# Turning the keys of an attention layer with an ordinary matmul in place of TensorE's transpose mode

**Profile.** One profiled execution on the slowest core, in us unless ns is written; L12 is line 12 of the kernel. 1 busy time (PEld: TensorE's weight loads), 2 busy tenths in 40 slices (PEclk: granted clock), 3 DMA queues, 4 the chain that ended last, 5 costly groups with the idle time before them and its releaser, 6 DMA issues.

```text
span 1563.1 us, 23820 instructions
## 1 busy us (share of the span) xinstructions
PE 1152.6 (74%) x3593; PEld 583.7 (37%) x3594; DVE 1138.9 (73%) x3489; ACT 772.6 (49%) x2086; POOL 910.4 (58%) x966
## 2 busy tenths in 40 slices
PE   0014788788879978878877878889787978777775
PEld 0001333344434434434433433444344434343433
DVE  3816888777777777767777777677777777767766
ACT  2403455445545645645545545545454545445442
POOL 7533666647747737765756647647474647446420
PEclk9998555555555555655556556555555555555555
DMA  7871111411111111111111101102011202011110
GB/s 273 223 299 22 24 23 24 32 17 27 27 24 26 27 22 24 26 30 20 26 29 24 33 14 26 32 16 34 14 27 25 32 15 35 15 27 31 25 20 1
DMA packets 83746, 66.15 MB, mean 42 GB/s; under 512 B 60118, under 2 KB 66902, under 8 KB 82966
## 3 DMA queue, kind: packets, MB, share of 16 engines
q0 software_dynamic: 31232, 35.52, 12.7%
q1 hardware_dynamic: 51730, 24.05, 6.0%
q10 hardware_dynamic: 772, 6.47, 1.0%
HBM read 53.82 MB, written 18.04 MB: 46 GB/s over the span
## 4 chain that ended last, share of the span: by engine, by line
DVE 20%; PE 19%; issue 18%; POOL 13%; DMA 9%; DVEq 7%; ACT 4%; SPq 2%; ACTq 1%; POOLq 0%
POOL got L542 12%; PE p L772 8%; DMA got<-bank,stage 6%; PE p_t L766 5%; PE p L779 5%; DVE part L1187 4%; ACT neg L643 3%; DVE keys L1139 3%; DMA stage<-slot_rows 2%; DVE keys L1145 2%; DVEq L349 2%; DVE held L1194 1%; DVEq L1173 1%; DVE top L1113 1%; ACT prob L651 1%
## 5 line engine op out<-in xcount | busy, mean ns | idle before, releaser
L542 POOL DMA_INDIRECT got<-bank,stage x832 | 794.4, 955 | 529.1 <-issue 254.1
L772 PE MATMUL p<-keys_t,w_keys 128*81 128x512 f32 x480 | 459.2, 1059 | 36.0 <-ACT keys_t L619 35.3
L1157 DVE SCALAR_TENSOR_TENSOR hid<-neg,coslopes,p 81x512 f32<-81x512 f32 x480 | 292.1, 609 | 111.3 <-ACT neg L643 56.3
L766 PE MATMUL p_t<-ident,keys 128*128 128x128 f32 x960 | 252.9, 415 | 139.1 <-DVE keys L1145 138.9
L789 PEld LDWEIGHTS p_s<-w,hid 128*128 128x128 f32 x960 | 233.0, 305 | 276.6 <-issue 276.3
L779 PE MATMUL p<-hid,w 81*64 81x256 f32 x960 | 254.5, 628 | 12.2 <-DVE hid L1157 11.9
L643 ACT ACTIVATE neg<-p 81x512 f32<-81x512 f32 x240 | 141.5, 589 | 198.9 <-PE p L772 198.6
L766 PEld LDWEIGHTS p_t<-ident,keys 128*128 128x128 f32 x960 | 178.8, 224 | 157.7 <-DVE keys L1145 157.4
L789 PE MATMUL p_s<-w,hid 128*128 128x2 f32 x960 | 196.2, 309 | 14.1 <-DVE hid L1157 13.8
L619 ACT ACTIVATE keys_t<-p_t 128x512 f32<-128x512 f32 x240 | 141.3, 589 | 72.2 <-PE p_t L766 71.7
L772 PEld LDWEIGHTS p<-keys_t,w_keys 128*81 128x81 f32 x480 | 79.7, 224 | 209.5 <-issue 209.5
(11 more groups left out here) (165 smaller groups left out, 870.9 us busy)
## 6 DMA issues: line engine op xcount, KB each, us to landing
got<-bank,stage POOLq DMA_INDIRECT x832
bank<-main SPq DMA_DIRECT2D x2, 3104.0 KB
group_row<-sorted_rows SPq DMA_DIRECT2D x17, 204.0 KB
stage<-slot_rows SPq DMA_DIRECT2D x208, 2.0 KB
row_sb<-hist SPq DMA_DIRECT2D x4, 800.0 KB, 27.8
bank<-tag_table SPq DMA_DIRECT2D x1, 3125.0 KB
bank<-artist_table SPq DMA_DIRECT2D x1, 3125.0 KB
main<-tag_table ACTq DMA_DIRECT2D x1, 3104.0 KB
```

Source lines behind the costliest of these rows:

```text
L542: pool.indirect_dma_start(out=tile[k][:, t, :], out_offset=None, in_=bank, in_offset=bass.IndirectOffsetOnAxis(ap=by[k][:, t:t + 1].bitcas ...
L766: mm = pe.transpose(p_t[k][:, t * P:(t + 1) * P], keys[k][:, t, :], ident[:, :])
L772: pe.matmul(p_0[k][0:X0, :], w_keys[:, :], keys_t[k][:, :], start=False, stop=True, skip_group_check=True).then_inc(s_l0[k], 1)
L1157: dve.scalar_tensor_tensor(hid, neg, coslope, x, ALU.mult, ALU.add).then_inc(done, 1)
```

**Starting point.**

| what | value |
|---|---|
| median of 3 runs | 1563.07 us (1560.72 to 1564.83) |
| the profiled execution | 1565.03 us, span 1563.1 us |
| TensorE matmul (PE) busy | 1152.6 us (74%) |
| TensorE weight load (PEld) busy | 583.7 us (37%) |
| VectorE (DVE) busy | 1138.9 us (73%) |
| ScalarE (ACT) busy | 772.6 us (49%) |
| GpSimd (POOL) busy | 910.4 us (58%) |
| mean granted clock of TensorE | 0.588 of full speed |

**Reference program.**

```
B, T, E = 2048, 200, 64
q    = tag_table[target_tag]
keys = tag_table[hist_tags] + artist_table[hist_artists]
att_in = concat([q, keys, q - keys, q * keys])            # per user and item
h = prelu(att_in @ att_w0.T + att_b0, att_a0)             # 256 -> 80
h = prelu(h @ att_w1.T + att_b1, att_a1)                  # 80 -> 40
score = h @ att_w2.T + att_b2, masked past seq_lengths
hist_att = softmax(score) @ keys
feat = concat([user_table[user_id], q, artist_table[target_artist], hist_att])
out = sigmoid(mlp(feat))                                  # 256 -> 128 -> 64 -> 1
```

**Modification.** In `turn`, the four calls that turn a chunk are ordinary matmuls with the block of keys as the stationary operand and the identity as the moving one. Their operands and the place where the results go are the same, and the two other transposes of the kernel (lines 808 and 824, one each per group) stay as they are.

```diff
             def turn(k, i):
                 pe.wait_ge(s_keys[k], i + 1)
                 for t in range(CHUNK):
-                    mm = pe.transpose(p_t[k][:, t * P:(t + 1) * P], keys[k][:, t, :], ident[:, :])
+                    mm = pe.matmul(p_t[k][:, t * P:(t + 1) * P], keys[k][:, t, :], ident[:, :], start=True, stop=True)
                 mm.then_inc(s_turned[k], 1)
```

**Estimate beforehand.** TensorE, VectorE and GpSimd were taken to limit the kernel in turn. Chunk 0's longer turns add +108 us, a higher clock gives back roughly half, leaving +50 to +60 us: 1615 us, range 1560 to 1685.

**Effect.** Change in run time: +3.8%.

| | kernel before | changed kernel |
|---|---|---|
| median | 1563.95 us (1560.72 to 1567.85, 4 runs) | 1622.59 us (1620.15 to 1626.14, 4 runs) |
| span of the profiled execution | 1563.1 us | 1624.2 us |
| mean granted clock of TensorE | 0.588 | 0.732 |
| TensorE busy | 1152.6 us (74%) | 1127.8 us (69%) |
| VectorE busy | 1138.9 us (73%) | 1136.5 us (70%) |

The ratio is 1.0377, with a 95% interval of 1.0358 to 1.0395. TensorE has 960 more matmuls and 960 more weight loads, and yet it is busy for less time, since it ran at a higher clock.

What follows compares the result with a forecast made beforehand.

Steps and rivals of the forecast that it cites:

- The price of a turn: Turn of four blocks in the loop: 1.94 to 2.1 us in place of 1.11, about +0.9 us for each of 240 turns.
- The turn of chunk 1 would vanish in TensorE's idle time: In each pass, TensorE's idle 1.2 us ahead of the turns mostly takes up chunk 1's longer turn.
- TensorE's slack would be gone: In the loop, TensorE's own work goes from 9.6 to about 11.4 us a pass, above the 10.13 us period.
- The clock would rise to about 0.61: TensorE's granted clock, 0.56 mid-kernel, rises to about 0.61 as longer turns make full-clock stretches more common, giving back roughly half.
- Gross +108 us, half given back: Chunk 0's turn lengthens the chain by 120 x 0.9 = +108 us; the clock gives back roughly half, leaving +50 to +60 us.
- Most of it in the passes, 15 us at the changes of group: Of the net +50 to +60 us, most falls in the passes, some 15 us at the 16 group changes.
- The way to a faster kernel: Clock 2.4 GHz for most of the loop, group changes some 2 us shorter each, about 1530 us; faster by over 0.3%: 0.11.
- The floor that the forecast put there: GpSimd's gathers in the loop: eight of 955 ns with gaps, some 10.0 us; passes stay at 10 us even with faster TensorE.

**Why the forecast held, and where its steps were off.**

The main cause is the longer turn of the keys: four ordinary fp32 matmuls are eight MATMUL and eight LDWEIGHTS instructions where transpose mode has four of each, 2.08 us in place of 1.11 us at the half clock. TensorE does layer 1 right behind a turn, and VectorE waits for it: that wait grew from 44.4 to 130.9 us, the largest change among VectorE's waits, which come to +58.8 us together against +61.1 us in the span. A part of the price came back through TensorE's clock, which went from 0.588 to 0.732. Transpose mode done twice, with the same eight and eight instructions, took 1619.17 us, against 1622.59 us for the change: so it is the number of instructions, and hardly the mode.

- **Time and direction.** 1615 us was forecast and 1622.59 us measured, 3.8% slower than before, inside the range of 1560 to 1685 us.
- **The price of a turn** was taken from layer 0, which streams the same 512 columns in the same fp32: 1.94 to 2.1 us. It measured 2.08 us at 1.2 GHz and 1.16 us at 2.4 GHz. This step was right for the half clock; with the clock as it came, chunk 0's turn took 1.86 us on average in place of 1.10. The Trainium skill ("Perfetto Trace Analysis", Transposes) says to use the transpose for a logical transpose and not a standard matmul; this case agrees, by 59 us. The Trainium skill ("TensorE: Matmul & The Clock Gate", Terms) calls transpose mode 4 times faster for fp32; measured here it was 2.08 against 1.11 us, 1.9 times, and the measurement decides.
- **The turn of chunk 1 would vanish in TensorE's idle time.** This held inside a group and failed at its end. With chunk 1's turn alone made ordinary the kernel took 1591.64 us, 25 us over the kernel before. In that kernel the pass ahead of a change of group grew from 12.77 to 14.09 us on average, the others by less than 0.1 us.
- **TensorE's slack would be gone.** This failed: its idle time ahead of the turns grew from 139.1 to 207.5 us. Part of it is the clock, and with it TensorE's speed, which rose with the load. But the idle time is also no slack to be filled: nearly all of it lies ahead of chunk 0's turn (on average 0.94 us a pass, against 0.13 us ahead of chunk 1's, in the kernel before), where TensorE waits for keys that VectorE can only make after the work that waits for TensorE. With chunk 0's turn alone ordinary and the clock still at 0.60 it was 0.96 us, as before.
- **The clock would rise to about 0.61.** That longer turns raise it was right for the change, and the size was wrong: 0.732. In the passes looked at it rose behind the unbroken turn, layer 1 and layer 0 of chunk 0, and a long turn in chunk 1 then kept it up for the whole of that chunk. Without the latter, with chunk 0's turn alone ordinary, the clock hardly rose (0.60) and the kernel took 1648.0 us, more than with both turns ordinary. One added matmul of 512 zero columns in TensorE's idle time brought that same kernel to a clock of 0.787 and 1590.84 us.
- **Gross +108 us, half given back.** Near to what was measured, but by luck: the two turns alone cost 82 and 25 us, 107 us together, of which 48 us come back when both are long. The 108 us had been built as 120 turns of chunk 0 at 0.9 us and none of chunk 1.
- **Most of it in the passes, 15 us at the changes of group.** The changes of group alone make 12.7 us, near the 15. But the rest is not spread over the passes as the sum had it: the 15 passes ahead of a change make 23.3 us, the 76 others inside a group only 17.5 us and those of the first group 5.9 us. In a pass from the middle of a group chunk 0's turn took 0.63 us more, layer 0 behind it 0.39 us less, since the clock rose on the way, and the pass 0.24 us more. At the change of group that was looked at TensorE had idled for 3.18 us and the turn was made at 1.2 GHz. In the passes ahead of a change VectorE's wait for layer 1 grew by 16.0 us and that for the softmax weight by 10.2 us; why just there wasn't isolated.
- **The way to a faster kernel**, the clock at 2.4 GHz for most of the loop and about 1530 us, did not come about. With the added matmul of zero columns in the changed kernel the clock was 0.842, and it still took 1605.87 us, as the changes of group got longer (299.1 us for the 15, from 290.6). Even where the same matmul lifted the clock of the kernel before to 0.749 its time was the same (ratio 1.000), with the passes inside a group at 10.11 us on average, the pace of GpSimd's gathers. The floor that the forecast put there is real; the gain at the changes of group is not shown by any run.

**What to carry to other kernels.**

Price an fp32 turn by its instructions: an ordinary fp32 matmul with the identity has twice those of transpose mode and took nearly twice as long (2.08 against 1.11 us for four blocks), and it costs what waits directly behind it, here layer 1 and VectorE, even if TensorE has idle time elsewhere in the pass. Where TensorE's clock changes level inside a pass, the costs of two parts need not add up, as here 82 and 25 us came to 59: look at the clock stretch by stretch before you say what undoing one part will bring. A kernel that sits on another engine's floor, as this one did on GpSimd's, may gain nothing from a faster TensorE and still lose when TensorE's part of the loop gets longer.

**What the runs showed of the hardware that I had not expected.**

- Less work on TensorE can be slower: with eight matmuls in chunk 0's turn alone the kernel took 1648.0 us, with eight in both turns 1622.59 us. The granted clock was 0.60 and 0.732.
- Useless work can make a kernel faster: one matmul of 512 zero columns per pass took 57 us off one kernel and about 17 us off another, and nothing off the kernel before.
- The busy share of TensorE doesn't tell its clock: between 400 and 800 us the kernel before had it busy for 332.29 us at a clock of 0.56, the changed kernel for 307.05 us at 0.76.
- Transposes made twice raise the clock as ordinary matmuls do: from 0.588 to 0.755, against 0.732.
